# Small cross-attention: values projected transposed, four head pairs side by side, then masked and turned

## The chip, the cores and the metric

The kernel runs on one core of one Trainium2 chip. The metric is the device time of one execution in microseconds (us), the median of several runs. The engines are named as in the profile: PE (TensorE, matrix products), PEld (its weight loads), DVE (VectorE), ACT (ScalarE), POOL (GpSimd) and SP (the DMA queue's engine). "L785" is line 785 of the kernel before.

## The reference

The program is two layers of a model over 128 sequences of 32 tokens of width 256, each with a context of 257 tokens. The part that matters is the first one, a cross-attention with 16 heads of 16 columns, in which head h sees only every 16th key, from key h on, so 16 keys for each head and sequence:

```python
Q = (q @ Wq.T + bq).reshape(Bb, Tq, H, dh).transpose(0, 2, 1, 3)
K = (k @ Wk.T + bk).reshape(Bb, Tk, H, dh).transpose(0, 2, 1, 3)
V = (v @ Wv.T + bv).reshape(Bb, Tk, H, dh).transpose(0, 2, 1, 3)
L = Tk // s
idx = jnp.arange(H)[:, None] + s * jnp.arange(L)[None, :]
Kg = jnp.take_along_axis(K, idx[None, :, :, None], axis=2)
Vg = jnp.take_along_axis(V, idx[None, :, :, None], axis=2)
scores = jnp.einsum('bhqd,bhld->bhql', Q, Kg) / math.sqrt(dh)
attn = jax.nn.softmax(scores, axis=-1)
out = jnp.einsum('bhql,bhld->bhqd', attn, Vg)
```

After it come a distance-weighted attention, a layer of experts, a second layer with self- and cross-attention and a feed-forward part, a differential attention with a feed-forward part, and a product-key part. All of them are as before in the change.

## The kernel before, in words

The 128 sequences are worked off in 8 groups of 16 sequences (512 tokens, four tiles `t` of 128 rows). Each group goes through two streams: a `front` (small cross-attention to experts) and a `back` (the rest). While the front of one group runs, the back of the group before it runs on the same engines. In group 0 there is only a front, and a last pass has only a back. The order of the two streams is one string, `ORDER`, written out by hand, which every engine follows: each engine has one queue, in order, and waits on counters (`pe_done`, `vec_done`, `act_done`) that the others raise. `A["exp0", t]` is the value that ScalarE's counter has once the exponential of tile t is done.

The small cross-attention is a pipeline over `i` = 0 to 5. Step i works on the projections and scores of tile i, the weighted sum of tile i - 1 and the output projection of tile i - 2; between two steps of it stands one step of the back's large cross-attention (scores at L1011, transposes at L1019 and L1020, weighted sum at L1034). A tile holds four sequences `b`. The host lays the keys out so that the 256 keys of a sequence stand by head, in two halves `f` of eight heads.

- Keys (L756): for each half and each of four pairs of heads `j` the 32 weight columns of the pair are multiplied with the 32 keys of that pair only, for four sequences at once (128 columns); four pairs write the four 32-row strips of a bank. VectorE adds the bias and spreads each strip over a masked layout, `keyT` (L1552).
- Values (L785): for each half and each sequence all 128 keys of the half (as weights, 128 wide) are multiplied with all 128 value columns of the half. VectorE masks the result to the blocks that a head may see, `valM` (L1576, 1024 columns at once).
- Scores (L793), maximum and difference on VectorE (L1584, L1586), exponential on ScalarE (L1273), transposes of the weights (L767) and their copy (L1270), weighted sum with `valM` (L775), the division by the sum on VectorE (`l0 o`, L1568), then the output projection (L727, ScalarE's copy L1255, L731).

The context of tile i + 2 is fetched by SP once tile i's values are projected (`v0`). PSUM banks 0 and 1 hold keys and then values, bank 2 the scores, bank 3 transposes and output, bank 4 the weighted sum.

## Time and profile before

| | |
|---|---|
| median of 3 runs | 3131.4 us (3129.05 to 3138.68) |
| the profiled execution's own time | 3140.29 us |
| its span, from first to last instruction | 3138.5 us |
| mean granted TensorE clock | 0.878 of full speed |
| PE, PEld busy | 2457.6 us (78%), 1825.9 us (58%) |
| DVE, ACT, POOL busy | 1821.0 us (58%), 861.1 us (27%), 903.9 us (29%) |
| DMA | 392.29 MB, 125 GB/s over the span |

Busy shares are means over stages with different limits. A matmul's record includes its way through the array, and records of one run overlap, so the busy time of a group of matmuls is the time that they cover together, not the count times the mean of one. One fp32 matmul of 128 columns shows as two records, one transpose as one.

### The profile page before, as it was taken

The page shows a single profiled execution, that of the slowest core. Times are in us where ns is not written, and L with a number is a line of the kernel's source. Part 1 is how long each engine was busy: PE and PEld are TensorE (multiplying, and loading weights), DVE is VectorE, ACT ScalarE, POOL GpSimd, SP SyncE. Part 2 cuts the span into 40 slices and gives each one's busy share as a digit, 9 for nine tenths or more (in the row PEclk, how much of TensorE's full clock was granted, in tenths as well). Part 3 has the DMA queues.
Part 4 walks back from the last instruction along what each step waited for, and adds up shares of the span by engine and source line. Part 5 has one row for each costly group of instructions (what it writes and reads, how often), then busy time and mean ns, then how long its engine had stood idle before and what let it go on. Part 6 is the DMA issues. An engine that isn't in the chain of part 4 may idle for free. (4 is left out here: it accounts for less than half of the span.)

```text
span 3138.5 us, 47359 instructions
## 1 busy us (share of the span) xinstructions
PE 2457.6 (78%) x16456; PEld 1825.9 (58%) x16456; DVE 1821.0 (58%) x7126; ACT 861.1 (27%) x1917; POOL 903.9 (29%) x1124
## 2 busy tenths in 40 slices
PE   4796898768995889958987789958899589877644
PEld 3584567545774558735685557735587356853432
DVE  2313556756658448574567566484485745673557
ACT  1212242222422233222422224222332224222211
POOL 0102114322234124241143223341242411432052
PEclk8797899979997899978998899978999689986667
DMA  7175146240642326241452416433262414623100
GB/s 241 56 272 185 68 131 212 68 165 30 203 162 102 134 84 213 95 155 57 134 209 68 165 47 201 147 111 126 84 214 94 151 61 133 210 68 112 27 0 7
DMA packets 215211, 392.29 MB, mean 125 GB/s; under 512 B 83872, under 2 KB 168096, under 8 KB 189760
## 3 DMA queue, kind: packets, MB, share of 16 engines
q1 hardware_dynamic: 208832, 372.49, 34.8%
q0 software_dynamic: 6144, 16.79, 1.7%
q8 instruction: 132, 2.16, 0.3%
q14 instruction: 103, 0.84, 0.1%
HBM read 350.55 MB, written 38.67 MB: 124 GB/s over the span
## 5 line engine op out<-in xcount | busy, mean ns | idle before, releaser
L921 PE MATMUL ps<-xbT,stream 128*128 128x128 f32 x2560 | 314.0, 276 | 4.6 <-DMA stream<-in_experts 3.8
L921 PEld LDWEIGHTS ps<-xbT,stream 128*128 128x128 f32 x2560 | 303.4, 192 | 17.9 <-DMA stream<-in_experts 9.2
L503 POOL TENSOR_TENSOR rstdB<-veB,mhalf 128x2 f32<-128x2 f32 (+1 forms) x112 | 82.0, 732 | 640.4 <-DVE veB L1526 640.4
L305 POOL TENSOR_TENSOR hTB<-pb,sbuf 128x2048 f32<-128x2048 f32 x32 | 152.5, 4780 | 378.2 <-DVE pb L1938 378.2
L503 POOL TENSOR_TENSOR rstdA<-veA,mhalf 128x3 f32<-128x3 f32 (+1 forms) x32 | 23.2, 726 | 544.7 <-DVE veA L1526 544.7
L1146 PE MATMUL ps<-ident,work 128*50 128x128 f32 x32 | 12.0, 375 | 192.8 <-POOL work L666 130.1
L934 PE MATMUL ps<-stream,hTA 128*128 128x256 f32 x640 | 152.5, 381 | 12.0 <-issue 7.6
L921 PE MATMUL ps<-xbT,ctxA 128*128 128x128 f32 x1280 | 157.2, 276 | 0.8 <-DMA ctxA<-in_experts 0.8
L921 PEld LDWEIGHTS ps<-xbT,ctxA 128*128 128x128 f32 x1280 | 151.8, 192 | 8.9 <-issue 3.1
L1336 ACT COPY yb<-ps 128x256 f32<-128x256 f32 x120 | 44.3, 369 | 380.6 <-PE ps L934 380.6
L1170 PE MATMUL ps<-aTB,w1a 128*128 128x256 f32 x512 | 126.6, 391 | 19.3 <-ACT work L1458 17.6
L1760 DVE TENSOR_TENSOR hTA<-ps,hTA 128x512 f32<-128x512 f32 x120 | 81.7, 686 | 94.4 <-PE ps L921 94.0
L934 PEld LDWEIGHTS ps<-stream,hTA 128*128 128x128 f32 x640 | 115.4, 190 | 28.5 <-issue 16.1
L721 PE MATMUL ps<-cmat,aTB 128*128 128x512 f32 x256 | 121.5, 619 | 5.6 <-DVE sbuf L2011 5.6
L1146 PEld LDWEIGHTS ps<-ident,work 128*50 128x50 f32 x32 | 3.7, 115 | 209.6 <-POOL work L666 207.5
L1170 PEld LDWEIGHTS ps<-aTB,w1a 128*128 128x128 f32 x512 | 96.7, 194 | 47.0 <-ACT work L1458 25.9
L884 PE MATMUL ps<-aTA,stream 128*128 128x512 f32 x256 | 118.7, 608 | 5.1 <-DVE hTA L1690 5.1
L621 POOL TENSOR_TENSOR mx<-mx,mhalf 128x16 f32<-128x16 f32 x32 | 93.0, 2907 | 98.2 <-DVE mx L1958 98.1
L1049 PE MATMUL ps<-aTB,w1x 128*128 128x512 f32 x256 | 120.6, 608 | 0.9 <-ACT aTB L1220 0.9
L1179 PE MATMUL ps<-w2a,work 128*128 128x256 f32 x512 | 114.0, 381 | 7.4 <-ACT work L1458 7.4
L1059 PE MATMUL ps<-w2x,hTB 128*128 128x256 f32 x512 | 113.1, 379 | 0.8 <-ACT hTB L1383 0.8
L1328 ACT ACTIVATE hTA<-ps 128x512 f32<-128x512 f32 x120 | 71.7, 597 | 140.7 <-PE ps L921 139.6
(318 smaller groups left out, 5716.3 us busy)
## 6 DMA issues: line engine op xcount, KB each, us to landing
stream<-in_experts SPq DMA_DIRECT2D x88, 1024.0 KB, 5.1
stream<-in_experts SPq DMA_DIRECT2D x88, 512.0 KB, 5.9
ctxA<-in_experts SPq DMA_DIRECT2D x40, 1024.0 KB, 5.5
work<-in_ctxT SPq DMA_DIRECT2D x32, 1028.0 KB, 7.1
hTB<-in_ctxN SPq DMA_DIRECT2D x32, 1024.0 KB, 8.2
down<-in_experts SPq DMA_DIRECT2D x40, 512.0 KB, 6.3
ctxA<-in_ctxT SPq DMA_DIRECT2D x16, 1024.0 KB, 9.7
stream<-in_ctxT SPq DMA_DIRECT2D x16, 1024.0 KB, 12.2
```

The costliest lines, as they stand in the source:

```text
L305: return e.tensor_tensor(out.rearrange("p (a d h) -> p a d h", a=8, d=16), a.unsqueeze(2).broadcast_to([P, 8, 16, 16]), vals[:, t, :].rear ...
L503: nc.gpsimd.tensor_tensor(out[:, span(tag, p)], ve[:, span(tag, p)], mhalf[:, 0:len(PARTS[tag][p])], ALU.pow).then_inc(pool_done, O.step(t ...
L621: nc.gpsimd.tensor_tensor(mx[:, (i - 1) % 2, 0:16], mx[:, (i - 1) % 2, 16:32], mhalf[:, 0:16], ALU.pow).then_inc(pool_done, O.step("rms", ...
L721: ins = mm(out, aT[:, k, t * P:(t + 1) * P], wt[:, k, cols], start=k == 0, stop=k == KT - 1)
L884: ins = mm(ps[:, 2 * (f % 2) + u, :], up_down(w_up[0])[:, u, k, f * P:(f + 1) * P], aTA[:, k, :], start=k == 0, stop=k == KT - 1)
L921: ins = mm(ps[:, 2 * (b % 2) + u, f * P:(f + 1) * P], wu[:, u, k, f * P:(f + 1) * P], xbT[:, b % 2, k, :], start=k == 0, stop=k == KT - 1)
L934: ins = mm(ps[:, 4, 0:D], hb[:, b % 2, f * P:(f + 1) * P], wd[:, f, :], start=f == 0, stop=f == HID // P - 1)
L1049: ins = mm(ps[:, 5 + f % 2, :], kt(w1)[:, k, f * P:(f + 1) * P], aTB[:, k, :], start=k == 0, stop=k == KT - 1)
L1059: ins = mm(ps[:, (7, 5)[t % 2], 0:D], hF[:, f, t * P:(t + 1) * P], w2v[:, f, :], start=f == 0, stop=f == FF // P - 1)
L1170: ins = mm(ps[:, bank, f % 2 * 2 * P:(f % 2 + 1) * 2 * P], kt("w1a")[:, k, f * P:(f + 1) * P], aTB[:, k, cols], start=k == 0, stop=k == KT ...
L1179: ins = mm(ps[:, bank, t % 2 * D:(t % 2 + 1) * D], hF2[:, f, t % 2 * P:(t % 2 + 1) * P], w2v[:, f, :], start=f == 0, stop=f == FF // P - 1)
L1760: vv.tensor_tensor(hb[:, b % 2, :], ps[:, 2 * (b % 2) + 1, :], hb[:, b % 2, :], ALU.mult).then_inc(vec_done, V.step("hid", b))
```

## The change

The values are projected in the form of the keys: for each half and each pair of heads the pair's 32 weight columns times the 32 keys of the pair, four sequences side by side, so that PSUM holds values transposed (columns of a head on rows). This runs right behind the keys, into the same bank, with one signal for both (`v0`). VectorE then spreads the four strips over a block layout with the head mask, `valT` (two products of 512 columns), PE turns it with eight 128x128 transposes (`vM`), and ScalarE copies the 1024 columns into `valM`. The scores move to bank 4 beside the weighted sum and now wait for the output of the tile before; they stand ahead of the transposes. On VectorE the sums and reciprocals of the tile before move ahead of the key products. `valT` lies in a part of `stream` that is not in use at that time.

```diff
--- before.py
+++ after.py
@@ -168,6 +168,7 @@
 
 
         ctxA = [a.rearrange("p (k b n) -> p k b n", k=KT, b=BT) for a in (ctxA0, stream[:, 0, 0:2048])]
+        valT = stream[:, 1, 2048:3072].rearrange("p (f b j n) -> p f b j n", f=2, b=BT, j=4)
         keyT = stream[:, 1, 0:2048].rearrange("p (s f n) -> p s f n", s=2, f=2)
         qT = hTA[:, 0:1024].rearrange("p (k n) -> p k n", k=KT)
         valM = hTA[:, 1024:3072].rearrange("p (s f b n) -> p s f b n", s=2, f=2, b=BT)
@@ -746,16 +747,20 @@
                                 pe.wait_ge(ctxA_in[t % 2], 16 * (t // 2 + 1))
                                 if t == 0:
                                     pe.wait_ge(act_done, A["n0", "T", T - 1])
-                                else:
-                                    pe.wait_ge(vec_done, V["valM", t - 1])
                                 for f in range(2):
                                     for k in range(KT):
                                         for j in range(P // S):
                                             heads = slice(f * P + S * j, f * P + S * (j + 1))
                                             keys = ctxA[t % 2][:, k, :, heads].rearrange("p b (h l) -> p h b l", h=2)
-                                            ins = mm(ps[S * j:S * (j + 1), f, 0:P], kt("wk0")[:, k, heads], keys,
+                                            ins = mm(ps[S * j:S * (j + 1), 0, f * P:(f + 1) * P], kt("wk0")[:, k, heads], keys,
                                                      start=k == 0, stop=k == KT - 1)
-                                    ins.then_inc(pe_done, PE.step("k0", t, f))
+                                for f in range(2):
+                                    for k in range(KT):
+                                        for j in range(P // S):
+                                            heads = slice(f * P + S * j, f * P + S * (j + 1))
+                                            ins = mm(ps[S * j:S * (j + 1), 0, 256 + f * P:256 + (f + 1) * P], kt("wv0")[:, k, heads],
+                                                     ctxA[t % 2][:, k, :, heads], start=k == 0, stop=k == KT - 1)
+                                ins.then_inc(pe_done, PE.step("v0", t))
                             if 1 <= i <= T:
                                 t = i - 1
                                 pe.wait_ge(act_done, A["exp0", t])
@@ -767,7 +772,7 @@
                                     ins = tr(ps[:, 3, f * P:(f + 1) * P], pbA[:, t % 2, f * P:(f + 1) * P], ident)
                                 ins.then_inc(pe_done, PE.step("pT0", t))
                                 pe.wait_ge(act_done, A["pT0", t])
-                                pe.wait_ge(vec_done, V["valM", t])
+                                pe.wait_ge(act_done, A["valM", t])
                                 if t >= 1:
                                     pe.wait_ge(vec_done, V["l0", "o", t - 1])
                                 for b in range(BT):
@@ -778,23 +783,24 @@
                                 ins.then_inc(pe_done, PE.step("pv0", t))
                             if i < T:
                                 t = i
-                                for f in range(2):
-                                    pe.wait_ge(vec_done, V["keyT", t, f])
-                                    for b in range(BT):
-                                        for k in range(KT):
-                                            ins = mm(ps[:, f, b * P:(b + 1) * P], ctxA[t % 2][:, k, b, f * P:(f + 1) * P],
-                                                     kt("wv0")[:, k, f * P:(f + 1) * P], start=k == 0, stop=k == KT - 1)
-                                ins.then_inc(pe_done, PE.step("v0", t))
+                                pe.wait_ge(vec_done, V["keyT", t, 1])
                                 pe.wait_ge(act_done, A["qT", 1])
                                 if t >= 1:
-                                    pe.wait_ge(vec_done, V["sub0", t - 1])
+                                    pe.wait_ge(vec_done, V["l0", "o", t - 1])
                                 for b in range(BT):
                                     for f in range(2):
-                                        ins = mm(ps[S * b:S * (b + 1), 2, f * P:(f + 1) * P],
+                                        ins = mm(ps[S * b:S * (b + 1), 4, 256 + f * P:256 + (f + 1) * P],
                                                  qT[:, f, t * P + S * b:t * P + S * (b + 1)],
                                                  keyT[:, t % 2, f, :].rearrange("p (h b l) -> p h b l", h=8, b=BT)[:, :, b, :],
                                                  start=True, stop=True)
                                 ins.then_inc(pe_done, PE.step("s0", t))
+                                pe.wait_ge(vec_done, V["valT", t])
+                                if t >= 1:
+                                    pe.wait_ge(act_done, A["valM", t - 1])
+                                for f in range(2):
+                                    for b in range(BT):
+                                        ins = tr(ps[:, 1 + f, b * P:(b + 1) * P], valT[:, f, b].rearrange("p j n -> p (j n)"), ident)
+                                ins.then_inc(pe_done, PE.step("vM", t))
                             if i >= 2:
                                 t = i - 2
                                 pe.wait_ge(vec_done, V["l0", "o", t])
@@ -1269,6 +1275,10 @@
                                     act.wait_ge(pe_done, PE["pv0", t - 2])
                                 nc.scalar.copy(pTA[:, t % 2, :], ps[:, 3, 0:256]).then_inc(act_done, A.step("pT0", t))
                             if i < T:
+                                act.wait_ge(pe_done, PE["vM", i])
+                                if i >= 2:
+                                    act.wait_ge(pe_done, PE["pv0", i - 2])
+                                nc.scalar.copy(valM[:, i % 2].rearrange("p f b n -> p f (b n)"), ps[:, 1:3, :]).then_inc(act_done, A.step("valM", i))
                                 act.wait_ge(vec_done, V["sub0", i])
                                 sa(pbA[:, i % 2, :], pbA[:, i % 2, :], ACT.Exp, scale=0.25).then_inc(act_done, A.step("exp0", i))
                             if i >= 2:
@@ -1539,47 +1549,49 @@
 
                         yield from norm("n0", xA, xnA, smallA, before=lambda t: v.wait_ge(x_in[t], 16))
                         yield
-                        hm = w["headmask"].unsqueeze(1)
+                        hm = w["headmask"].rearrange("p (j n) -> p j n", j=4).unsqueeze(1)
                         heads_of = w["headmask"].rearrange("p (j h l) -> p j h l", j=4, h=2)[:, :, :, 0]
                         for i in range(T + 2):
+                            if 1 <= i <= T:
+                                t = i - 1
+                                v.wait_ge(act_done, A["exp0", t])
+                                own_steps()
+                                vv.tensor_reduce(smA, pbA[:, t % 2, :].rearrange("p (h l) -> p h l", h=H), AX.X,
+                                                 ALU.add).then_inc(vec_done, V.step())
+                                own_steps()
+                                vv.reciprocal(riA, smA).then_inc(vec_done, V.step())
                             if i < T:
                                 t = i
                                 if t >= 2:
                                     v.wait_ge(pe_done, PE["s0", t - 2])
+                                v.wait_ge(pe_done, PE["v0", t])
                                 for f in range(2):
-                                    v.wait_ge(pe_done, PE["k0", t, f])
-                                    mine = ps[:, f, 0:P].rearrange("p (h n) -> p h n", h=2).unsqueeze(1)
+                                    mine = ps[:, 0, f * P:(f + 1) * P].rearrange("p (h n) -> p h n", h=2).unsqueeze(1)
                                     vv.scalar_tensor_tensor(keyT[:, t % 2, f, :].rearrange("p (j h n) -> p j h n", j=4, h=2),
                                                             mine.broadcast_to([P, 4, 2, 64]), w["bk0"][:, f:f + 1],
                                                             heads_of.unsqueeze(3).broadcast_to([P, 4, 2, 64]), ALU.add,
                                                             ALU.mult).then_inc(vec_done, V.step("keyT", t, f))
                             if 1 <= i <= T:
                                 t = i - 1
-                                v.wait_ge(act_done, A["exp0", t])
-                                own_steps()
-                                vv.tensor_reduce(smA, pbA[:, t % 2, :].rearrange("p (h l) -> p h l", h=H), AX.X,
-                                                 ALU.add).then_inc(vec_done, V.step())
-                                own_steps()
-                                vv.reciprocal(riA, smA).then_inc(vec_done, V.step())
-                                own_steps()
                                 v.wait_ge(pe_done, PE["pv0", t])
                                 if t >= 2:
                                     v.wait_ge(pe_done, PE["l0", "oT", t - 2])
+                                own_steps()
                                 vv.tensor_tensor(obA[:, t % 2, :].rearrange("p (h l) -> p h l", h=H),
                                                  ps[:, 4, 0:256].rearrange("p (h l) -> p h l", h=H), b16(riA, 16),
                                                  ALU.mult).then_inc(vec_done, V.step("l0", "o", t))
                             if i < T:
                                 t = i
-                                v.wait_ge(pe_done, PE["v0", t])
-                                if t >= 2:
-                                    v.wait_ge(pe_done, PE["pv0", t - 2])
-                                vv.tensor_tensor(valM[:, t % 2].rearrange("p f b n -> p (f b) n"),
-                                                 ps[:, 0:2, :].rearrange("p f (b n) -> p (f b) n", b=BT),
-                                                 hm.broadcast_to([P, 2 * BT, P]), ALU.mult).then_inc(vec_done, V.step("valM", t))
+                                if t >= 1:
+                                    v.wait_ge(pe_done, PE["vM", t - 1])
+                                for f in range(2):
+                                    mine = ps[:, 0, 256 + f * P:256 + (f + 1) * P].rearrange("p (b n) -> p b n", b=BT).unsqueeze(2)
+                                    vv.tensor_tensor(valT[:, f], mine.broadcast_to([P, BT, 4, 32]), hm.broadcast_to([P, BT, 4, 32]),
+                                                     ALU.mult).then_inc(vec_done, V.step("valT", t))
                                 v.wait_ge(pe_done, PE["s0", t])
                                 if t >= 2:
                                     v.wait_ge(pe_done, PE["pT0", t - 2])
-                                sv = ps[:, 2, 0:256].rearrange("p (h l) -> p h l", h=H)
+                                sv = ps[:, 4, 256:512].rearrange("p (h l) -> p h l", h=H)
                                 own_steps()
                                 vv.tensor_reduce(mxA, sv, AX.X, ALU.max).then_inc(vec_done, V.step())
                                 own_steps()
```

## Rows read from the trace of the kernel before

**Rows 1.** Groups of PE instructions by line: shapes, count | busy us, mean ns | idle before.

```profile
L785 PE MATMUL ps<-wv,ctxA 128*128 128x128 f32 x512 | 67.6, 295 | 1.0 <-DVE stream L1552 0.9
...
L785 PE MATMUL ps<-wv,stream 128*128 128x128 f32 x512 | 61.4, 278 | 0.0
...
L756 PE MATMUL ps<-ctxA,wk 128*32 128x128 f32 x512 | 22.3, 329 | 14.3 <-DMA ctxA<-in_ctxT 14.3
...
L756 PE MATMUL ps<-stream,wk 128*32 128x128 f32 x512 | 17.9, 281 | 0.8 <-DVE hTA L1576 0.8
```

**Rows 2.** The same view of DVE and ACT.

```profile
L1552 DVE SCALAR_TENSOR_TENSOR stream<-ps,bk,headmask 128x512 f32<-128x512 f32 x64 | 45.7, 745 | 37.8 <-PE ps L756 37.1
...
L1576 DVE TENSOR_TENSOR hTA<-ps,headmask 128x1024 f32<-128x1024 f32 x32 | 39.2, 1225 | 97.7 <-PE ps L785 97.7
...
L1568 DVE TENSOR_TENSOR obA<-ps,riA 128x256 f32<-128x256 f32 x32 | 13.6, 424 | 3.7 <-PE ps L775 2.6
...
L1282 ACT COPY cmat<-ps 128x1024 f32<-128x1024 f32 x2 | 2.0, 1012 | 8.5 <-PE ps L819 8.5
```

**Rows 3.** Timeline, group 4, tile 0: start us, duration us, instruction [idle before].

```profile
1394.74 1.08 PE L756 MATMUL ps<-ctxA,wk 128*32 128x128 f32 x32
...
1400.49 1.09 PE L1011 MATMUL ps<-work,aTB 128*32 128x257 f32 x16
...
1401.50 1.08 PE L756 MATMUL ps<-stream,wk 128*32 128x128 f32 x32
```

**Rows 4.** Timeline, group 4, end of tile 1.

```profile
1408.61 1.09 PE L1011 MATMUL ps<-work,aTB 128*32 128x257 f32 x16
...
1410.67 0.44 PE L1019 MATMUL ps<-ident,pb 128*128 128x128 f32 x2 [0.97 <-DVE w L1825]
...
1411.15 1.08 PE L756 MATMUL ps<-ctxA,wk 128*32 128x128 f32 x32
```

**Rows 5.** Timeline, group 4, tile 3.

```profile
1426.17 1.08 PE L756 MATMUL ps<-stream,wk 128*32 128x128 f32 x32
...
1427.18 0.44 PE L767 MATMUL ps<-ident,pbA 128*128 128x128 f32 x2
...
1428.68 3.84 PE L785 MATMUL ps<-wv,stream 128*128 128x128 f32 x32
...
1434.83 0.42 ACT L1273 ACTIVATE pbA<-pbA 128x256 f32<-128x256 f32 x1 [6.80 <-DVE pbA L1586]
...
1435.56 1.13 PE L731 MATMUL ps<-wo,oTA 128*128 128x256 f32 x4 [2.07 <-ACT oTA L1255]
...
1436.62 1.09 PE L1011 MATMUL ps<-work,aTB 128*32 128x257 f32 x16
```

**Rows 6.** Timeline of PE, runs of transposes in group 1's back and in the last pass.

```profile
473.30 1.06 PE L1111 MATMUL ps<-ident,hTB 128*128 128x128 f32 x8
...
2974.88 6.92 PE L1111 MATMUL ps<-ident,hTB 128*128 128x128 f32 x32
```

**Rows 7.** Windows during the second run: stretch, length, PE busy, clock, DMA share, GB/s.

```profile
2980.00:2981.00 1.00, 1.00 (x6) 0.50 0.00 0
2981.00:2982.00 1.00, 0.80 (x6) 0.99 0.00 0
```

**Rows 8.** The same windows behind the first output projection, groups 1 and 7.

```profile
326.00:328.00 2.00, 2.00 (x17) 0.50 0.00 0
...
2520.70:2522.70 2.00, 2.00 (x15) 0.50 0.00 0
```

**Rows 9.** Timeline of PE, first keys of groups 1 and 7, second keys of group 1.

```profile
298.11 1.93 PE L756 MATMUL ps<-ctxA,wk 128*32 128x128 f32 x32
...
306.00 1.08 PE L756 MATMUL ps<-stream,wk 128*32 128x128 f32 x32
...
2492.97 1.93 PE L756 MATMUL ps<-ctxA,wk 128*32 128x128 f32 x32
```

**Rows 10.** Timeline, group 0, keys of its third tile.

```profile
59.39 1.93 PE L756 MATMUL ps<-ctxA,wk 128*32 128x128 f32 x32 [14.32 <-DMA ctxA<-in_ctxT]
```

More of the change, by code:

```diff
@@ L1541, in front @@
                         yield
-                        hm = w["headmask"].unsqueeze(1)
+                        hm = w["headmask"].rearrange("p (j n) -> p j n", j=4).unsqueeze(1)
                         heads_of = w["headmask"].rearrange("p (j h l) -> p j h l", j=4, h=2)[:, :, :, 0]
                         for i in range(T + 2):
-                            if i < T:
-                                t = i
-                                if t >= 2:
-                                    v.wait_ge(pe_done, PE["s0", t - 2])
-                                for f in range(2):
-                                    v.wait_ge(pe_done, PE["k0", t, f])
-                                    mine = ps[:, f, 0:P].rearrange("p (h n) -> p h n", h=2).unsqueeze(1)
-                                    vv.scalar_tensor_tensor(keyT[:, t % 2, f, :].rearrange("p (j h n) -> p j h n", j=4, h=2),
-                                                            mine.broadcast_to([P, 4, 2, 64]), w["bk0"][:, f:f + 1],
-                                                            heads_of.unsqueeze(3).broadcast_to([P, 4, 2, 64]), ALU.add,
-                                                            ALU.mult).then_inc(vec_done, V.step("keyT", t, f))
                             if 1 <= i <= T:
@@ L1563, in front @@
                                 vv.reciprocal(riA, smA).then_inc(vec_done, V.step())
-                                own_steps()
+                            if i < T:
+                                t = i
+                                if t >= 2:
+                                    v.wait_ge(pe_done, PE["s0", t - 2])
+                                v.wait_ge(pe_done, PE["v0", t])
+                                for f in range(2):
+                                    mine = ps[:, 0, f * P:(f + 1) * P].rearrange("p (h n) -> p h n", h=2).unsqueeze(1)
+                                    vv.scalar_tensor_tensor(keyT[:, t % 2, f, :].rearrange("p (j h n) -> p j h n", j=4, h=2),
+                                                            mine.broadcast_to([P, 4, 2, 64]), w["bk0"][:, f:f + 1],
+                                                            heads_of.unsqueeze(3).broadcast_to([P, 4, 2, 64]), ALU.add,
+                                                            ALU.mult).then_inc(vec_done, V.step("keyT", t, f))
+                            if 1 <= i <= T:
+                                t = i - 1
                                 v.wait_ge(pe_done, PE["pv0", t])
@@ L1572, in front @@
                                 t = i
-                                v.wait_ge(pe_done, PE["v0", t])
-                                if t >= 2:
-                                    v.wait_ge(pe_done, PE["pv0", t - 2])
-                                vv.tensor_tensor(valM[:, t % 2].rearrange("p f b n -> p (f b) n"),
-                                                 ps[:, 0:2, :].rearrange("p f (b n) -> p (f b) n", b=BT),
-                                                 hm.broadcast_to([P, 2 * BT, P]), ALU.mult).then_inc(vec_done, V.step("valM", t))
+                                if t >= 1:
+                                    v.wait_ge(pe_done, PE["vM", t - 1])
+                                for f in range(2):
+                                    mine = ps[:, 0, 256 + f * P:256 + (f + 1) * P].rearrange("p (b n) -> p b n", b=BT).unsqueeze(2)
+                                    vv.tensor_tensor(valT[:, f], mine.broadcast_to([P, BT, 4, 32]), hm.broadcast_to([P, BT, 4, 32]),
+                                                     ALU.mult).then_inc(vec_done, V.step("valT", t))
                                 v.wait_ge(pe_done, PE["s0", t])
```

## The prediction

> **What bounds the kernel now.** I read the page first: TensorE (PE) is the busiest engine, but no engine is busy throughout, and the chain that ended last reaches back over the last group only, so neither tells what this change is worth. That has to be read from the stretch where the small cross-attention runs. I read four views of it.
>
> First the groups of instructions by line. The reader is to see two projections with the same number of matmuls, 1024 records each, at very different cost: the values (L785, weights 128 wide) take 67.6 + 61.4 = 129 us, the keys (L756, weights 32 wide, four column strips of the array at once) 22.3 + 17.9 = 40 us [rows 1].
>
> Second the timeline of one group in order. Seven of the eight groups have the same pattern, tile after tile: keys, scores weights, values, scores, then a step of the other stream (L1011). In group 4 the values' projection is one unbroken 3.84 us on PE [rows 5], and VectorE, ScalarE and the scores all wait for its end. So in this stretch PE's order of work sets the pace: four tiles from 1394.74 to 1436.62 + 1.09 = 1437.71, 43 us of a group of some 350 us. Third, the granted clock there [rows 8]. Fourth, group 0, which has no second stream and loads its third context tile late: its keys wait 14.32 us for a DMA [rows 10].
>
> **The change, part by part.** *Values' projection.* Sixteen matmuls of 32-wide weights take the place of sixteen 128-wide ones, the very form of the keys' projection. So 129 us of PE become about 40 us, 1.08 us a tile instead of 3.84 [rows 1, 5]. Keys and values are now one run of 64 records with one signal: 2 × 1.08 less the pipeline latency that they share, about 1.9 us; without sharing 2.16.
>
> *Turning.* Eight 128x128 transposes are added to each tile. The trace has exactly eight of them back to back at full clock: 1.06 us; at the low level 32 took 6.92 us, so eight 1.73 us [rows 6]. I take 1.06.
>
> *Masking.* VectorE loses one product of 1024 columns, 1.225 us, and gets two of 512. Half of the old one is 0.61 us, the broadcast form of the keys (L1552, also from PSUM) is 0.745 us [rows 2]. I take 0.70, nearer the dear end because its reads are broadcast too; a pair is 1.4 us. The whole run has 32 × (1.4 − 1.225) = 6 us more of VectorE.
>
> *Copy.* ScalarE gets a new 1024-column copy out of PSUM ahead of the exponential. The same size (L1282) took 1.01 us [rows 2]: 32 us in all, on an engine that mostly waits here.
>
> *New order.* The scores of a tile no longer wait for the values but for VectorE's two key products (0.745 each, [rows 2]) and, as they share a bank with the weighted sum, for the previous tile's output (L1568, 0.42). The previous tile's sums move ahead of the key products; what they wait for, the exponential, is then done while PE still projects, so this is costed at nothing; without that cover it would be about the 0.42 of an exponential a tile [rows 5]. Queued behind PE's new wait for the masked values are the transposes and then the other stream's step; behind ScalarE's new copy the exponential and the output copy. The context loads are released by the end of the projection, which comes some 3 us sooner; SP has nothing else to wait for there. The buffer bound to a wait on the masked product of the last tile is no longer waited for, but PE's order does the same.
>
> Now the sum, in group 4 at full clock, with 0.05 us from one engine's end to the next one's start.
>
> Tile 0, from the keys' start to the end of L1011. Before: 1394.74 to 1400.49 + 1.09 = 1401.58, 6.84 us [rows 3]. After: 1.9 (keys, values) + 0.05 + 1.45 (key products) + 1.4 (masking, over the scores) + 0.05 + 1.06 (turn) + 1.09 (L1011) = 7.0. Loss 0.15 us.
>
> Tile 1, same ends. Before: 1401.50 to 1408.61 + 1.09 = 1409.70, 8.20 us [rows 3, 4]. After: 1.9, then from the weights' transposes to the end of their product 1428.68 − 1427.18 = 1.50 as now in tile 3 [rows 5], then 0.47 (output), 1.4 (masking), 1.11 (turn), 1.09 (L1011): 7.5. The key products lie under this. Gain 0.7 us.
>
> Between tiles 1 and 2 PE now waits 0.97 us for VectorE, which comes late from mask, maximum and difference: 1409.70 to 1411.15 is 1.45 us [rows 4]. After, VectorE is through while PE still turns; what is left is the two transposes, 0.5 us. Gain 0.95 us.
>
> Tiles 2 and 3, which have the output projection in them. Before, tile 3: 1426.17 to 1437.71, 11.54 us [rows 5]. After: 1.9 + 1.50 + 0.47 + 1.4 + 1.11 = 6.4 to the end of the turn, then ScalarE's copy, 0.05 + 1.01, then from the exponential's start to the output projection 1435.56 − 1434.83 = 0.73 and from there to the end 1437.71 − 1435.56 = 2.15, both as now [rows 2, 5]. 10.4. Gain 1.1 us, twice.
>
> A group gains −0.15 + 0.7 + 0.95 + 2.2 = 3.7 us, not the 2.76 × 4 − 1.06 × 4 = 6.8 us that PE is relieved of: VectorE's masking and ScalarE's copy now stand in line. With the bounds of the masking (0.61 to 0.745, eight a group) it is 4.4 to 3.3, with 2.16 for the projections 1.0 less, so 2.3 to 4.4.
>
 At the low level PE work takes 6.92 × 8 / 32 = 1.73 for 1.06, 1.63 times as long [rows 6]. Before, the long values' run followed at once, and the low start cost 306.00 − 298.11 = 7.89 us from keys to keys against 1401.50 − 1394.74 = 6.76, so 1.1 us [rows 3, 9]. After, PE waits 1.5 us behind the first projections, so I let the low level last through the turn and L1011: (1.9 + 1.06 + 1.09) × 0.63 = 2.55 us. That takes back about 1.4 us in six groups. The wait for the output copy gets shorter by 0.6 us, so some of the falls there should go; I credit 0.5 us a group. Net 3.7 − 1.4 × 6 / 7 + 0.5 = 3.0 us.
>
> Seven groups: 21 us. Group 0: its first two tiles hide behind the DMA [rows 10], the last two run at the low level, where the longer chain loses what the shorter projection gains; 0, between −3 and +4. What comes after the stretch follows in order on PE and shifts with it. Against its own time, the profiled execution's 3140.3 us (span 3138.5), that is 3119 us; it lay 9 us over the median of the runs, 3131.4, so I expect a median of 3110 us.
>
> **The rivals.** *Lost to the clock (slower).* The unbroken values' run is what lifted the level; the new tile is made of bursts of 1 to 2 us with waits of 0.5 to 1.5 us between them. A further tile at the low level costs (1.9 + 1.1 for the weights' transposes and product without the copy + 1.06 + 1.09) × 0.63 = 3.2 us. So one more in each group is the point at which nothing is left (about 3133), and two cost 7 × (6.4 − 3.0) = 24 us: 3155. For it: the falls in [rows 8] come after thin stretches. Against: in the steady tiles 0.5 to 0.75 us are the longest waits, and now such waits pass without a fall. One tile 0.08, two or more 0.08.
>
> *Transposes leave the level low.* If a run of transposes alone could not lift the clock, the turn would take 1.73 in each of the 28 tiles: 28 × 0.67 = 19 us, a result of 3129. Against it: 32 transposes were alone on PE from 2974.88 on, and the clock went from 0.50 to 0.99 during them [rows 6, 7]. Chance 0.03. The Trainium skill, "TensorE: Matmul & The Clock Gate", section "Part 4: PE-mode transpose", says that the full clock does not engage for transposes, as they do not count as busy in the same way; by that rule this rival would be the forecast, and the trace disagrees.
>
> *All of PE's relief counts.* If the two new steps were hidden by the other stream, the gain would be 129 − 40 − 32 × 1.06 = 55 us [rows 1, 6]: 3076. Against it: in every tile the next PE work in order needs the masked and turned values or stands behind them. Chance 0.08.
>
> *Hidden anyway.* The stretch gets shorter, and a later wait that does not move (a load of weights or context) takes it back: 3131. For it: loads fill the start of the groups. Against: loads of this stretch are released by PE's own steps, which move with it. Chance 0.10.
>
> **How the numbers follow.** Forecast 3110 with 0.63; with 1.4 to 4.4 us a group, the bounds of the sum (2.3 to 4.4) and the clock's 0.7 at the lower one and nothing at the upper, and group 0 between its ends, its own range is 3097 to 3123. All cases: 3076 with 0.08, 3129 to 3133 with 0.21, 3155 with 0.08. A change of 0.3%, 9 us, is about what a measurement of this kernel can tell from none. Faster 0.71: the forecast and the full relief; same 0.20: hidden, one tile lost, transposes, less a hundredth; slower 0.09: two tiles lost and that hundredth. The range 3095 to 3133 leaves out the full relief and the slower case.
>
> **What would show it.** L785's group falls to about 40 us, and 256 transposes appear at about 34 us; the two masked products at 0.70 us; the ScalarE copy at 1.01 us. In group 4 the distance between the first two keys' starts stays at 6.8 to 7.1, the next falls from 9.65 to about 8.0. It would be wrong if the windows of these stretches show more of 0.50 than now, if PE's waits for ScalarE's new copy grow past 2 us, or if the groups' spacing stays at what it is although the stretch is shorter.

## The result and the profile after

The changed kernel takes 3091.8 us (median of 4 runs, 3089.4 to 3108.0), the kernel before 3133.1 us beside it (4 runs): a ratio of 0.988, 95% interval 0.984 to 0.992. It is faster by 41 us. The forecast was 21 us faster, 3110, with a range from 3095 to 3133; the result lies 3 us below that range.

The steps themselves are there as groups by line (line, engine, tiles, shapes, count | busy us, mean ns | idle before), values L761, scores L792, turn L802, masked product L1589, ScalarE's copy L1281:

```profile
L761 PE MATMUL ps<-ctxA,wv 128*32 128x128 f32 x512 | 23.0, 336 | 0.0
...
L761 PE MATMUL ps<-stream,wv 128*32 128x128 f32 x512 | 17.1, 273 | 0.0
...
L792 PE MATMUL ps<-stream,hTA 128*32 128x128 f32 x512 | 21.8, 281 | 29.6 <-DVE obA L1580 17.3 <-DVE stream L1570 12.2
...
L802 PE MATMUL ps<-ident,stream 128*128 128x128 f32 x256 | 41.4, 314 | 14.2 <-DVE stream L1589 14.2
...
L1589 DVE TENSOR_TENSOR stream<-ps,headmask 128x512 f32<-128x512 f32 x64 | 40.9, 681 | 0.0
...
L1281 ACT COPY hTA<-ps 128x1024 f32<-128x1024 f32 x32 | 32.4, 1012 | 143.7 <-PE ps L802 143.7
```

Against [rows 1, 2]: the values fell from 129 to 40.1 us, the two masked products take 0.681 us each, the copy 1.012 us. The turn takes 41.4 us in all, 7 more than forecast, as part of it ran at the lower level. The new waits show as idle time: the scores waited 29.6 us in all for VectorE, the turn 14.2.

Group 4 in order of time (start us, duration us, instruction [idle before]), tile 0, then tile 3 and what follows it:

```profile
1370.27 1.93 PE L755 MATMUL ps<-ctxA,wk 128*32 128x128 f32 x32
1371.97 1.70 PE L761 MATMUL ps<-ctxA,wv 128*32 128x128 f32 x32
1375.21 0.67 PE L792 MATMUL ps<-stream,hTA 128*32 128x128 f32 x16 [1.54 <-DVE stream L1570]
1376.41 1.73 PE L802 MATMUL ps<-ident,stream 128*128 128x128 f32 x8 [0.53 <-DVE stream L1589]
1378.07 1.96 PE L1017 MATMUL ps<-work,aTB 128*32 128x257 f32 x16
1379.78 1.23 PE L755 MATMUL ps<-stream,wk 128*32 128x128 f32 x32
...
1399.96 1.08 PE L755 MATMUL ps<-stream,wk 128*32 128x128 f32 x32
...
1405.24 1.09 PE L802 MATMUL ps<-ident,stream 128*128 128x128 f32 x8 [0.44 <-DVE stream L1589]
...
1408.02 1.13 PE L732 MATMUL ps<-wo,oTA 128*128 128x256 f32 x4 [1.46 <-ACT oTA L1261]
1409.08 1.09 PE L1017 MATMUL ps<-work,aTB 128*32 128x257 f32 x16
...
1417.45 0.53 PE L1025 MATMUL ps<-ident,pb 128*128 128x128 f32 x2 [1.54 <-DVE ri L1850]
...
1422.31 2.07 PE L732 MATMUL ps<-wo,oTA 128*128 128x256 f32 x4 [0.46 <-ACT oTA L1261]
```

Tile 0 starts at the lower level (keys 1.93 us, not the 1.08 of [rows 3]), and the turn (1.73) and L1017 (1.96) run at it too: 9.51 us from keys to keys, where the prediction had 6.8 to 7.1 for this group (the next distance, 1379.78 to 1387.67, is 7.89 for about 8.0). Tile 3 takes 1399.96 to 1410.17, 10.21 us, where it took 11.54 [rows 5]; the wait for ScalarE's output copy is 1.46 us where it was 2.07. Behind tile 3 the level falls again: the output projection that took 1.13 us at 1408.02 takes 2.07 at 1422.31.

**Where the 41 us come from.** The two profiled executions differ by 47.8 us of span (3138.5 and 3090.7; that of before lay 7 us above its median). By the first keys of each group they differ by 0.2 us ahead of group 0, 3.3 us in it, 6.3 us in each of groups 1 to 6 on average, and 6.3 us from the first keys of group 7 to the end. Cut groups 1 to 6 at the end of the fourth tile (the stretch that the forecast summed), at the end of the last L1034 (after: L1040; here called the tail, in which the last output projections and the other stream's weighted sums stand; their instructions and their order are not edited), and at the end of that stream's second feed-forward product:

| mean of groups 1 to 6, us | before | after | difference |
|---|---|---|---|
| stretch, keys to the fourth L1011 (L1017) | 43.9 | 40.6 | −3.2 |
| tail | 18.7 | 16.4 | −2.4 |
| from there to the end of the feed-forward | 42.7 | 42.4 | −0.2 |
| rest of the group | 260.5 | 260.0 | −0.5 |

Half of the gain lies behind the stretch, in work that the diff leaves alone, and most of that in the tail. (The rest of a group varies by 4 us from one group to the next, 258.7 to 262.7 before, so nothing is read from its 0.5.) These are the windows of the six tails (stretch of time, length, PE busy, granted clock, DMA share, GB/s), of before and then of after; the first one ends 0.8 us short of its tail, which is 19.1 us long:

```profile
342.20:360.50 18.30, 15.11 (x94) 0.69 0.31 116
710.30:727.50 17.20, 13.87 (x99) 0.80 0.33 122
1072.50:1091.60 19.10, 15.92 (x97) 0.69 0.29 111
1437.70:1456.80 19.10, 15.91 (x98) 0.69 0.30 111
1803.30:1822.40 19.10, 15.92 (x97) 0.68 0.30 111
2171.30:2190.20 18.90, 15.71 (x97) 0.70 0.30 111
```

```profile
334.70:351.80 17.10, 13.82 (x101) 0.80 0.33 123
697.80:712.10 14.30, 11.08 (x97) 1.00 0.39 148
1052.70:1067.20 14.50, 11.20 (x99) 1.00 0.38 146
1410.20:1429.10 18.90, 15.73 (x97) 0.70 0.30 112
1772.10:1791.10 19.00, 15.83 (x97) 0.69 0.30 112
2134.90:2149.20 14.30, 11.09 (x97) 1.00 0.39 148
```

The same work takes 14.3 us when the granted clock stays at 1.00 and 19 us when it falls to 0.50 on the way. Before, it fell in all six groups; after, in three.

### The profile page after: what moved, and what is told of

Same layout as the page of the kernel before. It is cut to its first block and busy times, and to the rows that moved or that the text cites. A ratio compares the mean times of both kernels' runs of the same rounds, so it can differ in the third digit from the quotient of the medians.

```text
span 3090.7 us, 47943 instructions
## 1 busy us (share of the span) xinstructions
PE 2388.5 (77%) x16712; PEld 1760.8 (57%) x16712; DVE 1822.7 (59%) x7158; ACT 891.3 (29%) x1949; POOL 903.8 (29%) x1124
## 5 line engine op out<-in xcount | busy, mean ns | idle before, releaser
L927 PEld LDWEIGHTS ps<-xbT,stream 128*128 128x128 f32 x2560 | 303.3, 192 | 19.4 <-DMA stream<-in_experts 10.7
L1176 PE MATMUL ps<-aTB,w1a 128*128 128x256 f32 x512 | 126.7, 392 | 19.3 <-ACT work L1468 17.7
```

Source lines behind the costliest of these rows:

```text
L927: ins = mm(ps[:, 2 * (b % 2) + u, f * P:(f + 1) * P], wu[:, u, k, f * P:(f + 1) * P], xbT[:, b % 2, k, :], start=k == 0, stop=k == KT - 1)
L1176: ins = mm(ps[:, bank, f % 2 * 2 * P:(f % 2 + 1) * 2 * P], kt("w1a")[:, k, f * P:(f + 1) * P], aTB[:, k, cols], start=k == 0, stop=k == KT ...
```

## The experiments

Theory A: the schedule in the stretch gave about what was summed, and the rest is the clock in work that the change does not touch. Theory B: the new order is worth more than was counted. Theory C: more of PE's relief of 55 us counts. "Low" below is time at the lower level, length × (1 − clock) × 2 of the windows. Times are medians; the kernel before ran beside each and had medians from 3129.9 to 3133.1 us.

**Fillers.** PE multiplies the unit matrix by itself in waits, in both kernels, so that it isn't idle there. The core of the edit (in the changed kernel five in place of seven, in another bank; in the kernel before the seven also wait for VectorE's output of the next tile, whose bank they use):

```
+def idle_work(n, place):
+    for _ in range(n):
+        mm(ps[:, place[0], place[1]:place[1] + P], ident, ident, start=True, stop=True)
 ...
 ins.then_inc(pe_done, PE.step(tag, "oT", t))
+if tag == "l0": idle_work(7 if t < 2 else 1, ...)
 pe.wait_ge(act_done, A[tag, "oT", t])
 ...
+if t == 3: idle_work(6, (0, 0))
 pe.wait_ge(vec_done, V["w4", t])
```

> The kernel before, with TensorE kept busy in waits: 128x128 multiplications of the unit matrix by itself, whose results nothing reads, seven behind the turn of the heads' outputs of tiles 0 and 1 and one for tiles 2 and 3, ahead of the wait for ScalarE's copy, and six ahead of the last tile's wait for w4. They are meant to fit into waits of 2.07, 0.46 and 1.54 us. Theory A (the schedule gave the change what was summed, some 3.2 us a group, and the rest of the 41 us is the clock at the higher level behind the stretch): the kernel before loses some 4.8 us a group there to the lower level in nearly every group, and with the waits filled it does not, so this comes out at about 3105 us (3098 to 3115) without any of the change. Theory B (the new order of the steps is worth more than was counted) and theory C (more of TensorE's relief counts): the fillers change nothing, 3128 to 3140.

> The changed kernel with the same fillers, five in place of seven, as the wait there is 1.46 us. Theory A: what is left of low clock behind and in the stretch goes too, some 2 to 3 us a group, 3076 us (3068 to 3086), and the gap between the two filled kernels is what the schedule gives, 25 us (20 to 32). Theories B and C: the gap between the two filled kernels stays at about 41 us or grows.

Measured: the kernel before with fillers 3091.9 us (ratio 0.987, 0.984 to 0.990, against 3132.1 us beside it), the changed one with fillers 3071.6 (0.980, 0.977 to 0.983). In the first, group 4's fillers and its tail, in the timeline and in windows:

```profile
1419.30 1.50 PE L726 MATMUL ps<-ident 128*128 128x128 f32 x12
1421.00 0.44 PE L1031 MATMUL ps<-ident,pb 128*128 128x128 f32 x2 [0.20 <-DVE ri L1850]
```

```profile
334.60:349.10 14.50, 12.99 (x115) 1.00 0.39 146
...
1413.70:1428.20 14.50, 12.98 (x115) 1.00 0.39 147
```

Instructions that compute nothing gave the kernel before as much as the whole change did. The wait of 1.54 us for w4 is now 1.50 us of fillers and 0.20 of wait, and all six tails take 14.5 us at 1.00. Theory A had the direction, but put the gain too low, at 3105 us: the fillers also cut low time in the stretch, 6.2 to 2.2 us a group, and behind the tail. Between the two filled kernels 20.3 us are left, just within A's 20 to 32 and against B and C, which had 41. It is a net figure: the tails are alike in both, but low time in the stretch is 2.2 us a group in the filled kernel before and 7.3 in the filled changed one.

**The order.** Further kernels separate the order of the steps from the way in which the values are made. The kernel before with the order alone (PE and VectorE; SP's next load waits for the values, which are now last):

```
+pe.wait_ge(vec_done, V["keyT", t, 1])
 (scores: 8 matmuls)
-for f in range(2):
-    pe.wait_ge(vec_done, V["keyT", t, f])
-    (values, 128 columns at a time)
+(values, 128 columns at a time)
 ...
+(sums and reciprocal of tile t - 1)
 (keys masked)
-(sums and reciprocal of tile t - 1)
 (output of tile t - 1)
-(values masked)
 (maximum, subtraction)
+(values masked)
```

> The kernel before with the change's order alone: scores ahead of the values' projection on TensorE, VectorE's sums ahead of the keys' masking and its maximum and subtraction ahead of the values' masking; the values are projected 128 columns at a time as before, masked as before and not turned. Theory B: the order by itself gives a good part of the 41 us, 3118 us or less. Theories A and C: the scores' 0.66 us and the exponential come some 4 us earlier within a tile, but the values' masking and the keys of the next tile end no earlier, so the schedule gives less than 1 us a group, 3126 to 3142, with whatever the clock adds.

Measured: 3099.6 us (0.989, 0.986 to 0.992): 32 us from the order alone, as theory B had it. Theory A's number for it, under 1 us a group, is wrong. One step goes beyond the change: here the maximum and the subtraction stand ahead of the values' masking, in the changed kernel behind it. So this is the order fitted to the old values, and not the change's own in every step. The output projection and the scores by line, before it and in it, show how it gains and what it pays:

```profile
L731 PE MATMUL ps<-wo,oTA 128*128 128x256 f32 x128 | 48.7, 516 | 40.6 <-ACT oTA L1255 40.6
...
L793 PE MATMUL ps<-stream,hTA 128*32 128x128 f32 x512 | 21.3, 279 | 0.0
```

```profile
L731 PE MATMUL ps<-wo,oTA 128*128 128x256 f32 x128 | 43.6, 470 | 14.8 <-ACT oTA L1255 14.8
...
L787 PE MATMUL ps<-stream,hTA 128*32 128x128 f32 x512 | 23.9, 304 | 14.5 <-DVE stream L1560 14.5
```

With the scores ahead of the 3.84 us of values the exponential comes that much earlier, and so does the output copy, which stands behind it on ScalarE: PE's wait for that copy falls from 40.6 to 14.8 us, and a new wait of 14.5 us for the masked keys takes part of it back. The stretch went from 43.9 to 41.0 us a group and the tail from 18.7 to 17.0. To take the tails out of the comparison, the same kernel with fillers:

> The kernel before with the change's order alone and with fillers (one behind each turn of the heads' outputs, as the waits are 0.46 us there, six ahead of the last w4). With the tails held at the higher level in all of them, the kernel before took 3091.9 us and the changed one 3071.6. If the order and the side-by-side values each give about half of what the schedule gives, 3078 to 3085 us; if the order gives all of it, 3072; if it gives none of it and its 32 us were all clock, 3092.

Measured: 3080.5 us (0.986, 0.983 to 0.989). With all tails at 1.00 the row is 3091.9, 3080.5 with the order, 3071.6 with order and values: 11.4 and 8.9 us. The fillers hold the tails alone, though: low time in the stretch is 2.2, 6.5 and 7.3 us a group in the three. The kernel with the order and without fillers has one stretch at 1.00 from end to end, in group 4:

```profile
1381.00:1420.30 39.30, 34.17 (x476) 1.00 0.40 137
```

Against 41.5 us before and 36.8 in the changed kernel at that level (both shown below), the order is worth 2.2 us a group and the values 2.5, about half each. In seven groups that is 15 of the 32 us that the order gave without fillers. Another 12 stand in the tails, which it leaves alone and which got 1.7 us shorter.

The other way round, the order is undone in the changed kernel, once the scores' place alone and once the sums' place too:

```
-(scores: 8 matmuls)
 pe.wait_ge(vec_done, V["valT", t])
 (turn: 8 transposes)
+(scores: 8 matmuls)
```

> The changed kernel with its order undone: the scores behind the values' turn on TensorE, VectorE's sums behind the keys' masking. The values are still projected side by side, masked and turned. If the order gives the change most of its gain, as the kernel before with the order alone suggests (32 us of 41), this falls back to about 3120 us. By the stretch at the higher level (order 2.0 us a group of 4.5 in all) it is 3092 + 7 x 2.0 = 3106 us by the schedule, with the clock to be read from the tails.

> The changed kernel with only the scores put back behind the values' turn on TensorE; VectorE's sums stay ahead of the keys' masking. With both put back it was 80 us slower (3167.8 against 3087 to 3092). If the scores' place alone does it, because the exponential waits for the turn and all that the turn waits for, 3150 us or more; if the sums' place does it, under 3115 us.

Measured: both undone 3167.8 us (1.015, 1.010 to 1.020), slower than the kernel before; the scores alone 3131.8 (1.001, 0.999 to 1.002), 40 to 45 us slower than the changed kernel and between its two bounds. The scores' place is worth 40 to 45 us, and the sums' place 36 more once the scores stand late; the sums' place by itself was not run. The turn by line and a stretch as a window, of the first of them:

```profile
L792 PE MATMUL ps<-ident,stream 128*128 128x128 f32 x256 | 43.1, 322 | 84.7 <-DVE stream L1588 84.7
```

```profile
295.40:343.70 48.30, 33.87 (x507) 22.96 (x506) 21.98 (x49) 10.66 (x25) 4.24 (x7) 0.82 0.33 111
```

The turn then waits 84.7 us for the masked values instead of 14.2, and PE at a mean clock of 0.82 has 17 us of low time in this stretch (20.8 on average, 8.8 in the changed kernel). By the schedule alone A had 3106; the two effects, longer waits and the level that falls in them, come together.

**The same work, moved in time.** Eight fillers ahead of tile 0's keys in every group; all else stays in its place:

```
 if t == 0:
     pe.wait_ge(act_done, A["n0", "T", T - 1])
+    idle_work(8, (0, 0))
```

> The kernel before with eight filler multiplications ahead of tile 0's keys in every group: TensorE has some 1.8 us more to do in order at the head of the stretch, and nothing else changes. By the schedule alone it is slower by 8 x 1.8 = 14 us, 3147 us. Theory A: as the level falls by where the waits lie in time and not by what the change does, the tails behind the stretch, which this does not touch, come out otherwise than in the kernel before (11 us of low clock in nearly every group), and the time with them: 3110 to 3140 us with some tails at 14.3 us.

> The changed kernel with eight filler multiplications ahead of tile 0's keys in every group, as the kernel before had them in another run (14 us of added work, which cost it nothing). By the schedule 3088 + 14 = 3102 us. Theory A: the tails that fall change, 14.3 to 14.5 us where they do not and 19 where they do, and the time lies between 3088 and 3118 by how many do; a result 5 us or more away from 3102 with tails changed speaks for it, one at 3102 with the same tails against it.

Measured: the kernel before 3126.6 us (median of 10, 3114.4 to 3138.6; ratio 1.000, 0.998 to 1.002), the changed one 3097.3 (0.991, 0.988 to 0.994). The first one's fillers in group 4, its stretch of group 1 and the tail behind it:

```profile
1384.62 3.35 PE L726 MATMUL ps<-ident 128*128 128x128 f32 x16
```

```profile
302.50:344.00 41.50, 34.17 (x475) 1.00 0.37 128
...
344.00:358.50 14.50, 11.20 (x101) 1.00 0.39 145
```

And of the second one, stretch and tail of group 1 and the tail of group 3:

```profile
296.00:332.80 36.80, 26.92 (x507) 1.00 0.43 144
...
332.80:351.90 19.10, 15.91 (x100) 0.69 0.29 111
...
1057.10:1071.40 14.30, 11.09 (x97) 1.00 0.38 148
```

Added work of 2.0 us a group (eight at the 0.25 us of the fillers above), 3.35 at the lower level, cost the kernel before nothing: in the profiled execution all six tails came out at 14.5 us. (That execution, 3114.4 us, is the fastest of its ten. Its mean granted clock was 0.896, that of the others 0.887 to 0.894; where they lost it is not shown.) In the changed kernel the fillers took nearly all low time out of the stretch (8.8 to 1.1 us a group) and the tails fell in five groups of six, not three. Its time lies 4.7 us from the 3102 of the schedule, just short of the 5 us that the expectation asked for; that the tails changed is as theory A had it. So whether an unedited tail falls depends on what ran ahead of it and when.

These runs give the schedule by itself, too, since both have a stretch at 1.00 from end to end: 41.5 us before and 36.8 after.

> The changed kernel, unchanged, for a second profile and more times. Theory A: 3089 to 3108 us as before, and the groups in which the tail behind the stretch runs at the lower level are not the same ones as in the first profile, with 4.6 us a group between the two levels. If the tail belongs to the change's schedule, the same three groups fall.

Measured: 3087.2 us (0.988, 0.985 to 0.991). The expectation that other groups fall is wrong for groups 1 to 6:

```profile
331.60:348.70 17.10, 13.82 (x100) 0.80 0.33 124
694.70:709.00 14.30, 11.08 (x98) 1.00 0.38 147
...
1407.00:1425.80 18.80, 15.63 (x97) 0.70 0.31 113
1769.10:1788.20 19.10, 15.93 (x97) 0.69 0.30 111
```

Groups 4 and 5 fall fully and group 1 halfway, as in the first profile. But not all of it repeats: group 7's tail took 17.0 us at a clock of 0.80 in the first profile and 14.5 at 1.00 in this one, and group 3's stretch 38.2 us at 0.96 and then 41.9 at 0.84. So in two executions of one kernel the falls were largely the same, and not wholly; a shift of a few microseconds ahead of them, as in the two kernels above, changed them more.

**ScalarE's copy last.** In the changed kernel the copy of the turned values moves behind the exponential and the output copy, first without and then with fillers, and at last with six more fillers ahead of tile 0's wait for the masked keys:

```
-(wait vM, pv0; copy of valM)
 act.wait_ge(vec_done, V["sub0", i])
 sa(pbA[:, i % 2, :], pbA[:, i % 2, :], ACT.Exp, scale=0.25)...
 if i >= 2:
     o_turn("l0", i - 2, oTA, 3)
+if i < T:
+    (wait vM, pv0; copy of valM)
```

> The changed kernel with one edit: ScalarE's copy of the turned values stands behind the exponential and behind the copy of the turned heads' outputs, not ahead of both. All theories: TensorE's wait of 1.46 us ahead of the output projection of tiles 0 and 1 shrinks to about 0.46, so 1.0 x 2 x 7 = 14 us and some more where the exponential comes earlier: 3078 us by the schedule. Theory A adds that the time moves by the clock as well, up or down by some 10 us, with groups in which the work behind the stretch, which the edit does not touch, takes 14.3 us at the higher level and about 19 when the level falls.

> The changed kernel with both edits at once: ScalarE's copy of the turned values last, and the fillers (two behind the turn of tiles 0 and 1, where the wait is now 0.46 us, one for tiles 2 and 3, six ahead of the last w4). Theory A: the 2.1 us a group that the moved copy gave in the stretch, and that the clock took back behind it, stay when the clock is held: stretch 37.7 us, tail 14.5, some 355.5 us a group and 3057 us in all (3050 to 3064). Against it, that the two overlap: 3070 us or more, as with the fillers alone.

> The changed kernel with ScalarE's copy last, the fillers, and six more of them ahead of tile 0's wait for the masked keys, 1.5 us long, where the lower level is still left in the stretch. Theory A: some 3 us of the stretch's 6.2 us of low clock go, 1.5 us a group or 10 us in all, 3042 us; if these falls are set by the waits of 0.83 and 1.31 us ahead of tile 0, which it leaves alone, 3050 us as without.

Measured: 3082.2 us (0.983, 0.980 to 0.987), 3052.1 us (0.976, 0.973 to 0.979) and 3051.5 us (0.976, 0.974 to 0.979). The output projection by line in the changed kernel and in the first of these, with the latter's tail of group 1, and then stretch and tail of group 3 in the second:

```profile
L732 PE MATMUL ps<-wo,oTA 128*128 128x256 f32 x128 | 46.5, 497 | 30.1 <-ACT oTA L1261 30.1
```

```profile
L732 PE MATMUL ps<-wo,oTA 128*128 128x256 f32 x128 | 45.3, 487 | 15.1 <-ACT oTA L1261 15.1
```

```profile
331.80:349.10 17.30, 14.14 (x97) 0.77 0.32 121
```

```profile
998.50:1034.80 36.30, 29.30 (x515) 0.95 0.45 149
...
1034.80:1049.20 14.40, 12.93 (x113) 1.00 0.39 147
```

The wait for the output copy falls from 30.1 to 15.1 us in all, and the stretch by 2.0 us a group, as expected. But without fillers the tails fall in all six groups, from 16.4 to 17.7 us on average, which takes part of it back: of 14 us or more, 5 to 10 are left against the changed kernel's 3087.2 and 3091.8. With the tails held, 19.4 us are left between this kernel and the changed one with fillers (3071.6), more than the schedule's 14. It beats both kernels, the changed one by 40 us and the one before by 78. The further six fillers gave nothing measurable, where theory A had 10 us: low time in the stretch stayed at 6.1 us a group, between none in group 2 and 10.1 in groups 5 and 6.

## Why the prediction was wrong

**The step that failed** is "What comes after the stretch follows in order on PE and shifts with it". The work behind the stretch did not only shift, it got shorter: by 3.1 us in each of groups 1 to 6 and by 2.6 behind group 7's stretch. That is 6 × 3.1 + 2.6 = 21 us, as much as the whole forecast. Some 16 of it stand in the tails (2.4 us a group, and 19.1 to 17.0 in group 7), as the clock fell in four tails of seven and no longer in all; the rest was not taken apart. The fillers show the cause in the tails: they hold all of these at the higher level, give the kernel before 40 us without the change, and leave 20.3 us between the two kernels, against a forecast of 21. It is luck that this half went the change's way: with the same schedule, eight fillers ahead of tile 0's keys, it is five tails of six that fall.

**The stretch.** Forecast −3.0 us a group, measured −3.2 and in group 7 −3.7, but as two errors that offset each other; that it agrees is luck. The schedule gave 41.5 − 36.8 = 4.7 us at the higher level, where the sum said 3.7, beyond its upper bound of 4.4: in the two kernels with shifted groups tile 1 gained 0.87 (forecast 0.7), the gap behind it 1.03 (0.95), tile 2 with the gap behind it 1.33 (1.1), tile 3 1.34 (1.1, though its own terms add up to 10.3 us and so to 1.2), tile 0 with the overlap behind it 0.18 (−0.15). The clock took more than the forecast's 0.7: before, the mean stretch lay 43.9 − 41.5 = 2.4 us over its length at the higher level, after, 40.6 − 36.8 = 3.8, so 1.4 us. Tile 0 is as told (the low level lasts through turn and L1017), but the credit of 0.5 us for falls that go in the stretch was not there: low time in it went up, from 6.2 to 8.8 us a group, which the prediction had named as a sign of its being wrong.

**Group 0** was put at nothing, from −3 to +4, and gave 3.3 us. Only 0.8 of that lies ahead of its fourth keys (41.6 us from its first ones, then 40.8), so this too comes mostly behind them; its cause was not tried.

**The sizes** of the new steps were right: values 40.1 us (about 40), masked products 0.681 (0.70), copy 1.012 (1.01), one turn 1.09 at the higher level (1.06).

**The rivals.** *Lost to the clock* named the right quantity with the wrong sign, and in the wrong place: it was priced in the stretch alone. Undoing the order shows that such losses are real: 20.8 us of low time a group, beside the longer waits. *All of PE's relief counts* is out: at the higher level the stretches differ by 4.7 us, 33 us in seven groups and not 55, and with the tails held 20 us are left. *Hidden anyway* is out: the distance between the groups fell by 6.3 us. *Transposes leave the level low* is out: a whole stretch with 32 transposes in it ran at 1.00, and the turn in it at 1.09 us. The rule of the Trainium skill behind that rival, "TensorE: Matmul & The Clock Gate", section "Part 4: PE-mode transpose", is not borne out by that window any more than by [rows 7].

The Trainium skill, "TensorE: Matmul & The Clock Gate", section "HAM oscillation — how this bites in real kernels", counts the cost of a fall as half the time at the lower level. In the tails 11.8 us of it would make 5.9 us by that, as an estimate; the rows give less, 19.1 − 14.3 = 4.8. The waits in it keep their length (0.46 us at either level), and the work takes less than twice as long: L1040 1.95 us for 1.09 in group 4 of the changed kernel.

What stays open is what makes the level fall in one group's tail and not in the next. The runs show that it largely repeats between two executions of one kernel, that a few microseconds of shift change it, and that no tail falls in any of groups 1 to 6 in the five kernels with fillers in their waits.

## What to carry to other kernels

Before summing a change in one stage, look at the granted clock of the stages behind it: where the same work takes 14.3 us in one group and 19 in the next, that difference is in play for any change that shifts it, up or down, and the forecast's range must hold it. To learn what a schedule is worth, fill the short waits of both kernels with idle multiplications and compare those, or compare stretches that ran at one level from end to end; the fillers here held the tails, but not the stretch. If the fillers alone make the kernel faster, keep them. Steps that move (the scores, the sums, ScalarE's copy) are worth as much as the steps that get cheaper, and are to be priced by the wait that they shorten.

## What was not expected of the hardware

Idle multiplications in five waits a group, 22 at 0.25 us or 5.5 us of work, made the kernel before 40 us faster. In the tails the level fell behind waits of no more than 1.54 us, while a whole stretch with waits of 0.44 to 1.53 us in it ran at 1.00; behind the same 1.54 us it fell in group 1 of one kernel and held in its group 3 (the changed kernel with eight fillers). Work of 2.0 to 3.35 us added at the head of every group left the time as it was (1.000, 0.998 to 1.002). And the order of two engines' steps, PE's and VectorE's, with the same instructions, was worth 76 to 81 us: 3167.8 against 3091.8 and 3087.2.
